# A Mamba and mixture-of-experts block on one core: expert rows added to the output in memory, router logits made by token, zeros sent behind the stores, states copied by ScalarE

**Profiler page.** How to read it: one execution, slowest core, us unless ns; L and a number is a source line. 1 busy time by engine, 2 the same in 40 slices (tenths; PEclk the granted TensorE clock), 3 DMA queues, 4 the chain that set the end, 5 groups by cost and what they waited for, 6 DMA issues and landing times.

```text
span 1432.3 us, 19565 instructions
## 1 busy us (share of the span) xinstructions
PE 1149.4 (80%) x5708; PEld 858.1 (60%) x5708; DVE 1307.1 (91%) x1773; ACT 942.7 (66%) x1478; POOL 934.0 (65%) x694
## 2 busy tenths in 40 slices
PE   2754899699898988799889978897989897979720
PEld 1322565366655767687677766676768676868610
DVE  6279999989999999999999999999899999999656
ACT  1344475553655688888888789878887888879300
POOL 3003699988995667766677677776777777677700
PEclk9876999999999999999999999999999999999865
DMA  9971456674574566676667567665765676577398
GB/s 344 421 281 45 138 161 217 202 234 151 187 225 153 184 211 218 203 229 212 217 224 232 183 210 255 215 194 194 258 209 210 190 248 211 197 268 233 121 301 285
DMA packets 125640, 310.52 MB, mean 217 GB/s; under 512 B 14096, under 2 KB 59296, under 8 KB 125408
## 3 DMA queue, kind: packets, MB, share of 16 engines
q1 hardware_dynamic: 98848, 248.35, 53.6%
q0 software_dynamic: 13152, 45.22, 8.0%
q10 hardware_dynamic: 13536, 15.73, 3.2%
HBM read 243.59 MB, written 65.65 MB: 216 GB/s over the span
## 4 chain that ended last, share of the span: by engine, by line
PE 25%; DVE 23%; issue 19%; POOL 15%; ACT 9%; DMA 6%; DVEq 1%; POOLq 0%; SPq 0%; ACTq 0%
POOL scanbuf L1107 11%; DVE scanbuf L1174 7%; DVE y L1163 6%; PE y L694 4%; PE fh L653 4%; PE fh L572 3%; POOL slot_inputs L1091 3%; PE fh L564 3%; PE po L597 2%; ACT scanbuf L895 2%; ACT L816 2%; PE po L635 2%; DMA xn_rows<-region 2%; DVE region L1184 2%; PE po L606 2%
## 5 line engine op out<-in xcount | busy, mean ns | idle before, releaser
L1107 POOL TENSOR_TENSOR scanbuf<-scanbuf,spreadbuf 128x1024 f32<-128x1024 f32 x256 | 603.0, 2356 | 263.2 <-DVE y L1163 249.4
L1174 DVE TENSOR_TENSOR_SCAN scanbuf<-scanbuf,state,y 128x512 f32<-128x512 f32 x384 | 468.2, 1258 | 0.0
L895 ACT ACTIVATE scanbuf<-region,am 128x512 f32<-128x512 f32 x512 | 340.0, 715 | 153.0 <-DVE scanbuf L1174 103.9
L1163 DVE TENSOR_TENSOR y<-region,spreadbuf 128x512 f32<-128x512 f32 x512 | 356.2, 738 | 0.0
L694 PE MATMUL y<-ident,scanbuf 128*128 128x128 f32 x2048 | 277.3, 280 | 74.2 <-POOL scanbuf L1107 74.0
L694 PEld LDWEIGHTS y<-ident,scanbuf 128*128 128x128 f32 x2048 | 238.8, 144 | 123.5 <-POOL scanbuf L1107 100.3
L653 PE MATMUL fh<-moebuf,wp 128*128 128x256 f32 x992 | 248.3, 395 | 32.2 <-ACT moebuf L901 30.1
L653 PEld LDWEIGHTS fh<-moebuf,wp 128*128 128x128 f32 x992 | 188.5, 197 | 83.5 <-ACT moebuf L901 40.5
L1113 POOL DMA_INDIRECT expert_outputs<-moebuf,iy x124 | 157.8, 1273 | 24.5 <-issue 18.2
L1174 DVE TENSOR_TENSOR_SCAN scanbuf<-scanbuf,y 128x512 f32<-128x512 f32 x128 | 148.4, 1198 | 0.3 <-ACT scanbuf L895 0.3
L1091 POOL DMA_INDIRECT slot_inputs<-moebuf,slot x96 | 114.0, 1187 | 22.6 <-issue 22.3
(11 more groups left out here) (135 smaller groups left out, 1432.7 us busy)
## 6 DMA issues: line engine op xcount, KB each, us to landing
spreadbuf<-bc_rows SPq DMA_DIRECT2D x256, 512.0 KB, 4.9
wp<-in_packs SPq DMA_DIRECT2D x62, 514.0 KB, 5.4
moebuf<-slot_inputs SPq DMA_DIRECT2D x62, 257.0 KB, 5.4
wp<-in_packs SPq DMA_DIRECT2D x62, 257.0 KB, 4.9
slot_inputs<-gatedbuf POOLq DMA_DIRECT2D x17, 899.5 KB, 28.9
region<-expert_outputs ACTq DMA_DIRECT2D x24, 512.0 KB, 5.9
partial_sums<-xa SPq DMA_DIRECT2D x16, 512.0 KB, 6.4
xa<-partial_sums SPq DMA_DIRECT2D x16, 512.0 KB, 5.1
```

The lines of the kernel that those rows point to most:

```text
L895: e = sa.activation(dA[q % DAR][:, i, :], delta[:, d, :], ACT.Exp, scale=am[:, at:at + 1])
L1107: gp.tensor_tensor(hC[q % 3], h[q % 3], Cb[k % 2], ALU.mult).then_inc(s_hC, 1)
L1163: dv.tensor_tensor(dBu[i][:, :], du[:, d, :], Bb[k % 2][:, i, :], ALU.mult).then_inc(s_dBu, 1)
L1174: dv.tensor_tensor_scan(h[q % 3][:, i, :], dA[q % DAR][:, i, :], dBu[i][:, :], 0.0 if first else state[:, at:at + 1], ALU.mult, ALU.add).t ...
```

**Starting point.**

- time, median of 3 runs: 1437.11 us (1432.99 to 1438.25)
- the profiled execution: its own time / its span: 1434.13 us / 1432.3 us
- VectorE busy: 1307.1 us (91%)
- TensorE matmul busy: 1149.4 us (80%)
- ScalarE busy: 942.7 us (66%)
- GpSimd busy: 934.0 us (65%)
- DMA, mean over the span: 217 GB/s

**Computes.**

```python
xn = layernorm(x)
# Mamba branch: 512 inner channels, 16 states each
x_, res = split(xn @ W_in)
u = silu(causal_conv4(x_) + conv_b)
delta, Bm, Cm = split(u @ W_x)
delta = softplus(delta @ W_dt + b_dt)
for t in tokens:                              # a recurrence per sequence
    state = exp(delta_t * A) * state + delta_t * Bm_t * u_t
    y_t = (state * Cm_t).sum(states)
mamba = ((y + u * D) * silu(res)) @ W_out
# 15 experts, 3 for each token, weights normalised over the 3
scores = softmax(xn @ gate_w.T)
w, idx = top_k(scores, 3);  w /= w.sum()
yexp_e = (gelu(g_e) * xh_e * mult_e) @ fc2_e.T + fc2_b_e   # xh, g = halves of xn @ fc1_e.T + fc1_b_e
moe = sum over the 3 of w * yexp_e
shared = the same form with 512 hidden channels, for all tokens
out = x + mamba + moe + shared
```

**Change tried.**

- **Sums in memory.** The sum of `x` and the shared expert is stored straight to `out`. A slot row has two more columns in place of one, the token's number (`RN`) and its weight (`RW`). ScalarE multiplies an expert's rows by that weight as it copies them, and GpSimd's scatter adds them to the rows of `out` in memory. The Mamba rows are copied by ScalarE (`take_out`), no longer added by VectorE, and added to `out` by a DMA that GpSimd issues, one for each chunk. Adding DMAs wait for each other. `partial_sums`, `expert_outputs` and the last stage are gone.
- **Empty slots** carry the number 4096, outside of `out`, and the scatter drops them.
- **Logits by token.** The transposed rows are the stationary operand and the result lies by token at once: 8 matmuls of 15 columns for each chunk, in place of 2 of 512 columns, a ScalarE copy and 4 small ones that turn it.
- **Zeros later.** The zero fill of `slot_inputs` waits until the transposed rows have been stored; before, it waited for `x` alone.
- **States.** The last column of each scan (`keep`) is copied by ScalarE, one step later in its program, and no longer by GpSimd. A scan waits for the copy three steps back.

```diff
-    part = dram("partial_sums", [NC, P, NT * DM])
-    ROW = DM + 1
+    ROW = DM + 2
+    RN, RW = DM, DM + 1
+    NOWHERE = float(2 * B * L)
     ZR = ND * TC // ROW
-    TRASH = 2 * ST
     x_slots = dram("slot_inputs", [SLOT_TILES * ST, ROW])
-    y_rows = dram("expert_outputs", [TRASH + TOPK * B * L, DM])
     xsl = x_slots.rearrange("(g t p) d -> g p t d", p=P, t=NST)
-    yr = y_rows[TRASH:TRASH + TOPK * B * L, :].rearrange("(k c t p) d -> k c p t d", k=TOPK, t=NT, p=P)
+    out_rows = out.rearrange("b l d -> (b l) d")
...
             def store_shared(c):
                 sp.wait_ge(s_oc, 2 * c + 2)
-                sp.dma_start(partc[c], xa[:, 0, :, :]).then_inc(s_xst, 16)
+                sp.dma_start(outc[c], xa[:, 0, :, :]).then_inc(s_xst, 16)
...
-                if r == 10 and c > 0:
-                    sp.wait_ge(s_sv, after("out", c - 1, 1))
-                    sp.dma_start(partc[c - 1], xa[:, 1, :, :]).then_inc(s_pst, 16)
-                elif r == 20:
-                    sp.wait_ge(s_xst, (c + 1) * 16)
-                    at_least(sp, s_pst, c * 16)
-                    sp.dma_start(xa[:, 1, :, :], partc[c]).then_inc(s_xa[1], 16)
-                    if c + 2 < NC:
-                        load_xnT(c + 2)
+                if r == 20 and c + 2 < NC:
+                    load_xnT(c + 2)
...
             def logits(c):
+
                 pe.wait_ge(s_xnT, (c + 1) * KM)
-                at_least(pe, s_lgTc, c - 1)
                 src = xnT[c] if c < 2 else xn_early[c % 2]
-                for m in range(KM):
-                    mm = pe.matmul(fh[c % 2][0:E, :], gw[:, m, :], src[:, m, :], start=(m == 0), stop=(m == KM - 1))
-                mm.then_inc(s_lgT, 1)
-
-            def turn_logits(c):
-                pe.wait_ge(s_lgTc, c + 1)
                 for t in range(NT):
-                    mm = pe.matmul(fh[2][:, (c * NT + t) * E:(c * NT + t + 1) * E], lgT[c % 2][:, t * P:(t + 1) * P],
-                                   ident[0:E, 0:E], start=True, stop=True)
+                    at = (c * NT + t) * E
+                    for m in range(KM):
+                        mm = pe.matmul(fh[2][:, at:at + E], src[:, m, t * P:(t + 1) * P], gw[:, m, :],
+                                       start=(m == 0), stop=(m == KM - 1))
                 mm.then_inc(s_lgf, 1)
...
+            def keep(q):
+                c, p, g, d, k = place(q)
+                at = d * N + g * NS
+                sa.wait_ge(s_h, 2 * q + 2)
+                sa.activation(state[:, at:at + NS], h[q % 3][:, :, TC - 1], ACT.Copy).then_inc(s_st, 1)
...
-                sa.activation(ys[i % 2][:, :, :], fh[0][:, :].rearrange("p (t d) -> p t d", d=DM), ACT.Copy)\
-                    .then_inc(s_my, 1)
+                sa.wait_ge(s_ow, i + 1)
+                for t in range(NST):
+                    e = sa.activation(ys[i % 2][:, t, :], fh[0][:, t * DM:(t + 1) * DM], ACT.Copy,
+                                      scale=ow[i % 4][:, t:t + 1])
+                e.then_inc(s_my, 1)
+
+            def take_row_weights(i):
+                sa.wait_ge(s_mx[i % 2], (i // 2 + 1) * 16)
+                at_least(sa, s_my, i - 3)
+                sa.activation(ow[i % 4][:, :], xs[i % 2][:, :, RW], ACT.Copy).then_inc(s_ow, 1)
+
+            def take_out(c, half):
+                sa.wait_ge(s_sf, after("out", c, half))
+                at_least(sa, s_pst, c * 16)
+                sa.activation(xa[:, 1, 2 * half:2 * half + 2, :], po[:, :].rearrange("p (t d) -> p t d", d=DM),
+                              ACT.Copy).then_inc(s_sv, 1)
...
+                if s > 0 and (s - 1) // 32 % CPB != CPB - 1:
+                    keep(s - 1)
...
-            gp.sem_inc(s_ga, CR)
-            for i in range(4):
-                gp.wait_ge(s_xq[i], 16)
+            gp.wait_ge(s_init, 4)
+            gp.memset(zero[:, :, RN], NOWHERE).then_inc(s_init, 1)
+            for i in range(2):
+                gp.wait_ge(s_xts[i], (NC // 2 - 1) * 16)
             gp.wait_ge(s_init, INIT)
...
-            def keep(q):
-                c, p, g, d, k = place(q)
-                at = d * N + g * NS
-                gp.tensor_copy(state[:, at:at + NS], h[q % 3][:, :, TC - 1]).then_inc(s_st, 1)
-
             def read_out(q):
 
                 c, p, g, d, k = place(q)
...
                 gp.tensor_tensor(hC[q % 3], h[q % 3], Cb[k % 2], ALU.mult).then_inc(s_hC, 1)
 
             def scatter(i, t):
+
+
                 if t == 0:
                     gp.wait_ge(s_my, i + 1)
                     gp.wait_ge(s_iy, i + 1)
-                gp.indirect_dma_start(y_rows[:, :], bass.IndirectOffsetOnAxis(iy[i % 4][:, t:t + 1], 0),
-                                      ys[i % 2][:, t, :], None).then_inc(s_mys[i % 2], 16)
+                    gp.wait_ge(s_xst, NC * 16)
+                    at_least(gp, s_mys[(i + 1) % 2], (i + 1) // 2 * NST * 16)
+                    at_least(gp, s_pst, mamba_rows_added(FIRST + PERIOD * i + 6) * 16)
+                gp.indirect_dma_start(out_rows, bass.IndirectOffsetOnAxis(iy[i % 4][:, t:t + 1], 0),
+                                      ys[i % 2][:, t, :], None, bounds_check=B * L - 1, oob_is_err=False,
+                                      compute_op=ALU.add).then_inc(s_mys[i % 2], 16)
+
+            def mamba_rows_at(q):
+
+                c, r = q // 32 - 1, q % 32
+                if c < 0 or r not in (9, 10, 11) or (q - FIRST) % PERIOD != 2:
+                    return None
+                return c
+
+            def mamba_rows_added(q):
+
+                return sum(mamba_rows_at(s) is not None for s in range(min(q, NQ)))
+
+            def add_mamba_rows(c, tiles_scattered):
+                gp.wait_ge(s_sv, after("out", c, 1))
+                gp.wait_ge(s_xst, (c + 1) * 16)
+                for i in range(2):
+                    at_least(gp, s_mys[i], (tiles_scattered + 1 - i) // 2 * NST * 16)
+                gp.dma_start(outc[c], xa[:, 1, :, :], accum_op=ALU.add).then_inc(s_pst, 16)
...
+                if mamba_rows_at(q) is not None:
+                    add_mamba_rows(mamba_rows_at(q), max(0, (q - FIRST - 7) // PERIOD + 1))
             for s in range(NQ, FIRST + PERIOD * (SLOT_TILES - 1) + 8):
                 if tile_at(s, 6) is not None:
                     scatter(tile_at(s, 6), 0)
                 elif tile_at(s, 7) is not None:
                     scatter(tile_at(s, 7), 1)
+            add_mamba_rows(NC - 1, SLOT_TILES)
+            gp.wait_ge(s_pst, NC * 16)
...
-                if not first:
-                    dv.wait_ge(s_st, kept(q - 32))
+                at_least(dv, s_st, kept(q - 3))
...
-            def add_out(c, half):
-                dv.wait_ge(s_sf, after("out", c, half))
-                dv.wait_ge(s_xa[1], (c + 1) * 16)
-                rows = xa[:, 1, 2 * half:2 * half + 2, :]
-                dv.tensor_tensor(rows, rows, po[:, :].rearrange("p (t d) -> p t d", d=DM), ALU.add).then_inc(s_sv, 1)
-
             def output_rows(i):
                 dv.wait_ge(s_mx[i % 2], (i // 2 + 1) * 16)
                 at_least(dv, s_mys[i % 2], (i // 2 - 1) * NST * 16)
-                dv.tensor_tensor(iy[i % 4][:, :], xs[i % 2][:, :, DM], trash[i % 2], ALU.max).then_inc(s_iy, 1)
+                dv.tensor_copy(iy[i % 4][:, :], xs[i % 2][:, :, RN]).then_inc(s_iy, 1)
...
-            for c, q, turn in pairs(dv):
-                dv.wait_ge(s_xa[q], (turn + (1 + NC)) * 16)
-                dv.wait_ge(s_gy[q], (turn + 1) * (TOPK * 16))
-                for k in range(TOPK):
-                    if k:
-                        dv.wait_ge(s_gv, c * ((TOPK - 1) * NT) + k * NT)
-                    for t in range(NT):
-                        row = xa[:, q, t, :]
-                        m = dv.scalar_tensor_tensor(out=row, in0=gy[q][:, k * NT + t, :],
-                                                    scalar=wk[:, bass.ds(c * (TOPK * NT) + k * NT + t, 1)], in1=row,
-                                                    op0=ALU.mult, op1=ALU.add)
-                        if k < TOPK - 1:
-                            m.then_inc(s_gv, 1)
-                        elif t == NT - 1:
-                            m.then_inc(s_ga, 1)
```

More of the change, by code:

```diff
@@ L109, in mamba_moe_block @@
         U = [U0, U1]
-        gy = [region[:, i * TOPK * NT * DM:(i + 1) * TOPK * NT * DM].rearrange("p (k d) -> p k d", d=DM)
-              for i in range(2)]
         scanbuf = sb("scanbuf", [P, 12 * NS * TC])
         tables = [scanbuf[:, i * TT * E:(i + 1) * TT * E] for i in range(14)]
-        lgT = [scanbuf[0:E, (14 + i) * TC:(15 + i) * TC] for i in range(2)]
         def group(i):
@@ L175, in mamba_moe_block @@
         iy = [sb(f"iy{i}", [P, NST], u32) for i in range(4)]
-        trash = [rows_of[:, NC * TOPK * NT + i * NST:NC * TOPK * NT + (i + 1) * NST] for i in range(2)]
+        ow = [sb(f"ow{i}", [P, NST]) for i in range(4)]
         y = [pb(f"y{i}") for i in range(4)]
@@ L210, in mamba_moe_block @@
         s_xt = [sem(f"xnT_loaded_{i}") for i in range(2)]
```

(72 more changed lines are left out.)

2 lines of the change are left out of this document (removed).

**Forecast.** Limits: DMA engines full with the zero fill in the front, VectorE in the loop, a serial stage at the end. Gains for end, front and loop: 1437 - 50 - 14 - 5 = 1368 us, range 1345 to 1394 us.

**Effect.** New time over old: 0.9602, so faster.

The changed kernel took 1378.05 us (median of 4 runs, 1373.0 to 1383.01), the kernel before on the same chip 1435.05 us (1432.14 to 1438.25). The ratio is 0.9602, with a 95% interval of 0.9559 to 0.9645: 57 us less. The profiled execution took 1378.49 us, its span is 1376.5 us.

What follows compares the result with a forecast made beforehand.

Steps and rivals of the forecast that it cites:

- The end: After VectorE's last addition: 61.7 us go, a copy, the last expert rows' landing and one adding DMA take 10 to 13; gain about 50 us.
- The front: Before the loop: with the zero fill behind the stores, the 28 us wait shrinks by about 15 us; gain about 14 us.
- The fear that the fill would delay the first loads of B and C: In the front: the later fill runs beside the routing arithmetic and may delay those loads a little; no separate size given.
- The loop: VectorE loses 14 additions of 0.70 us, 10 us; less 5 us of loss, net gain 5 us.
- the 5 us for new waits: In the loop: scans sometimes wait for ScalarE and GpSimd sometimes stalls on an adding DMA; 5 us of loss.
- three buffers cover a stall of GpSimd: In the loop: GpSimd will sometimes stall on an adding DMA, and three buffers cover most of it.
- ScalarE too full: In the loop: new ScalarE copies, at most some 40 us per 320 us where 50 are free, fit; scans sometimes wait.
- The bound of 0.4 us: In the loop: a ScalarE copy of 256 elements takes 0.4 us, used to bound its new copies.
- The strongest way to the other side: Loop: adding DMAs landing in 15 us or more block GpSimd before 62 tiles; 80 us, ending about 1445; slower: chance 0.04.

**Why the prediction came out right, and where its sum was off.**

**The main cause.** The kernel became 57 us faster, 1435.05 to 1378.05 us, because its last stage is gone: loads of the partial sums, loads of the expert rows, additions and stores, 61.7 us in which TensorE, ScalarE and GpSimd did nothing. With only that stage taken out of the kernel before, it took 1376.37 us, the time of the whole change. The rest of the change nearly cancels: a front (all before VectorE's first product of the loop) that is 21.9 us shorter and a loop that is 20.6 us longer.

The forecast was 1368 us, and a part of its being 10 us off and no more is luck: in the profiled executions the end (54.5 us, with the 2.8 us told of below) and the front (21.9 us) gave 12 us more than it said, and the loop 26 us less.

**The end, forecast 50 us, measured 51.7 us in its own terms: right.** The forecast put 10 to 13 us in place of the 61.7 us, for a copy, the landing of the last expert rows and one adding DMA. From the copy's end to the end of the span it was 10.0 us, 10.6 us with the copy. The stretch from VectorE's last product to the end of the span became shorter by 54.5 us; the other 2.8 us are TensorE's last matmuls, for which the forecast has no term. In the kernel before two groups of 8 of them ran at a granted clock of 0.50 and 0.53 of full speed and took 3.4 us each, in the changed kernel at 1.00 and 1.7 and 1.9 us; no run shows that the change is the cause. The expert rows had landed in time and did not delay it; GpSimd's last issue waited for ScalarE's copy.

**The front, forecast 14 us, measured 21.9 us: the right mechanism, sized too small.** The forecast took the wait for the store of the normalised rows to be made long by the zero fill, and expected TensorE to take over as the limit after 15 us. The landing of those stores fell from 34.0 to 5.1 us and TensorE was busy for all of the 29 us from 25 to 54 us, so it did take over. But the stores of the transposed rows had been held up as well: in the kernel before they were the second wait of the front, and their median landing was 8.9 us. It is 3.4 us now. The forecast named only the first. With the fill put back to its old place the loop started at 119.9 us in place of 99.5 us and the kernel took 1398.82 us, so the place of the fill is worth about 20 us. With the fill early, the logits by token are worth 1.5 us at most, which the spread of such starts covers; what they are worth with the fill late, where TensorE sets the pace (its matmuls for them take 18.0 us in place of 23.6 us), no run shows. The fear that the fill would delay the first loads of B and C came true for the loads and not for the loop: the first four took 9.0 to 16.1 us to land, where they had taken 3.8 to 7.7 us, but by 91.6 us they had all landed, before the first product at 99.5 us.

**The loop, forecast a gain of 5 us, measured a loss of 20.6 us: this step failed.** The term that was mis-sized is the 5 us for new waits; in its place stand some 30 us. The forecast counted 10 us for the additions that VectorE loses, and allowed 5 us for all new waits, with the argument that three buffers cover a stall of GpSimd. The buffers did cover the data: VectorE waited for no product of GpSimd. What they do not cover is the moment at which GpSimd works. Its product with C is placed beside VectorE's scans, and a late GpSimd makes it beside VectorE's own products, which then stand until it is over: all 37 that took over 1 us end 0.56 or 0.57 us after a product of GpSimd ends. One such product took 3.8 us for 0.69 us, and the 512 of them cost 380.1 us in place of 356.2 us, with the same median of 686 ns. VectorE's index copies and convolutions became 7.3 and 4.4 us longer in all. At step 96 of 256, with the adding scatters just begun (step 75) and two of the loop's seven adding DMAs of Mamba rows passed, the changed loop was still 7 us ahead of the old one; from there on it lost 27 us. The Trainium skill, page "SBUF — State Buffer", section "SBUF: two separate sides", says that VectorE and GpSimd share one pair of ports, that an operation of VectorE with two inputs in SBUF needs it against a GpSimd operation that reads SBUF, and that the lock is held for the whole instruction. This case's trace agrees: VectorE's product, with two such inputs, was held for 3.8 us, while the scans, which read one of their inputs from PSUM, kept their means (1258 ns in both kernels, and 1197 for 1198 ns in the first chunk of each sequence).

What makes GpSimd late are two things, and both are prices of adding in memory.

- It stands at the adding DMAs of the Mamba rows. One of them lands in 9.3 us, the next scatter must wait for it, and a step of the loop lasts 4.9 us (1242.7 us over 256 steps). In the worst case GpSimd stood for 7.1 us. With the rows of seven chunks stored by a plain DMA that nothing waits for, the kernel took 1355.66 us and its loop 1220.5 us: 22 us less.
- Its scatters are longer, 1855 ns for 1273 ns, 124 times. With the addition taken out the scatter took 1248 ns in place of 1861 ns and the kernel 1368.75 us in place of 1378.44 us: 9.7 us less. The bounds check is no part of it: without it the scatter still took 1861 ns.

The two were not taken away together, so how much of their effects is shared stays open. The loops of the profiled executions fell by 22 and 15 us, more than the some 30 us that there were to gain, so part of it must be shared.

The waits themselves were not tried away with the addition kept. The Trainium skill, page "DMA: Bandwidth & Descriptors", section "Rules for kernel authors", says why: an adding DMA reads its destination and writes it later, and what another one writes in between is lost. No run here shows that.

**ScalarE too full: named as a risk, not seen.** The forecast bounded its new copies at 0.4 us each; the copies of two columns took 0.19 us. VectorE waited for a decay of ScalarE for 0.3 us in the whole span, as before. With those copies back on GpSimd the kernel took 1382.32 us; that is not told from 1378.05 us, and by itself it does not clear ScalarE, because GpSimd got the work; the 0.3 us do. The bound of 0.4 us was a little low for the other copies: ScalarE's weighted copy of 256 elements took 0.46 us. ScalarE's busy time grew by 40.7 us over the whole kernel (942.7 to 983.4 us), no more than the forecast had bounded for a single window of 320 us.

**The strongest way to the other side** was that adding DMAs land in 15 us or more and block GpSimd before each of the 62 tiles. The adding scatter landed in 6.3 us where the plain one took 5.6 us, and scatters of two tiles lie three steps apart, so it was mostly the larger DMAs, which lie one step before a scatter, that blocked it. The way was real, but it cost the loop some 30 us (20.6 us net of the 10 us that VectorE was freed of) and not the 80 us and more that it needed.

**What to carry to other kernels.**

A serial stage at the end can be priced from the profile alone, and taking it out alone is the first experiment: here it gave the whole result. If work moves into a loop that one engine limits, ask not only whether the buffers cover a late helper, but also what the helper's work will run beside when it is late. An adding DMA that others must wait for should have more time to land than one step: its landing has to be compared with the distance to the next DMA that depends on it. No run here tried such a distance.

**What the runs showed of the hardware.**

- VectorE's product of two SBUF tensors that runs into a product of GpSimd is held until that is over: in all eight traces every one that took over 1 us (23 to 43 of 512) ended 0.56 or 0.57 us after a product of GpSimd. Its copy of two index columns was held too, up to 3.29 us for a median of 0.28 us. The scans, with an input in PSUM, never took over 1.28 us.
- Issuing an indirect DMA of 128 rows of 1 KB with an addition takes GpSimd 1.86 us, without it 1.25 us; a bounds check makes no difference (1.855 us with it, 1.861 us without). The same 49.52 MB of GpSimd's DMAs went in 29280 packets with adding scatters and in 17376 with plain ones, 96 more for each scatter.
- An adding DMA of 512 KB that GpSimd issues lands in 9.3 us (median of 8, from 5.9 to 10.4 us), a plain one in 6.2 us (median of 7).
- GpSimd's copy of two columns took 0.28 us on average in the kernel before (median 0.20 us) and 0.60 us (median 0.73 us) in the changed kernel with the copies put back, while ScalarE's took 0.19 us.
